# Attention plus FP4 FFN: the QKV and FFN stage cut into pieces at the ends of attention steps

### What does this kernel compute?

```python
xn = layernorm(x)
# attention
qkv = (xn @ W_qkv.T + b_qkv).reshape(B, T, 16, 24)          # q, k, v of 8 columns each
att = softmax(q @ k.T / sqrt(8))                             # per batch and head, 1024 x 1024
a   = (att @ v).reshape(B, T, 128) @ W_out.T + b_out
# FFN, fp4(.) = blockwise quantise and dequantise, scale = max|block| / 6
gate, up = fp4(xn) @ fp4(w_gate).T, fp4(xn) @ fp4(w_up).T
f   = fp4(silu(gate) * up) @ fp4(w_down).T
out = x + a + f
```

### Which lines change?

The kernel is rewritten around one loop of 268 steps, S = -12 to 255, that every engine runs through in order. Ahead of it stand only the layer norm and QKV of batch 0, with a short way through DRAM for the first heads, and the rounding of the weights and of the first x chunk. The row maxima of step S + 12, the scores and exponentials of step S and the product with the values of step S - 2 are as before. The rest (the weights' turns, QKV of the other six chunks, the FFN of all eight, one every 28 steps, and the projections of all but the last batch) is cut into pieces with fixed step numbers, each done at the end of its step by the engine in question. Pieces that end in `bank` or in `slot` (the double banks, renamed) take a turn in the same rotation as the scores or the row scores. The rounding arithmetic moves from VectorE to GpSimd but for maxima, reciprocals and bit masks; SiLU becomes half of gate x (1 + tanh(gate / 2)), with the tanh and two copies on ScalarE and the products on GpSimd. The down projection is added straight from PSUM by VectorE, 128 columns at a time.

```diff
--- before.py
+++ after.py
...
+FFN_AT, FFN_EVERY = -4, 28
+def ffn(c):
+    return FFN_AT + FFN_EVERY * c
+QKV_AT = {2: 3, 3: 13, 4: 69, 5: 77, 6: 125, 7: 133}
+NORM_AT = {2: -1, 3: 9, 4: 64, 5: 69, 6: 120, 7: 128}
+KPART_AT = {2: 6, 3: 16, 4: 72, 5: 80, 6: 128, 7: 136}
+QPART_AT = {2: 8, 3: 21, 4: 77, 5: 85, 6: 133, 7: 141}
+BIAS_AT = {0: 13, 1: 14, 2: 24, 3: 22, 4: 94, 5: 96, 6: 150, 7: 152}
+def proj(c):
+    return 64 * (c // 2 + 1) + 21 + c % 2 * 4
+WEIGHT_STEP = {-7: 0, -5: 1, -3: 2}
+XNT_STEP = {at: c for c, at in QKV_AT.items()}
+K_STEP = {at + 2: c for c, at in QKV_AT.items()}
...
+XQT_STEP = {ffn(c): c for c in range(CHUNKS)}
+GATE_STEP = {ffn(c) + 2 + 4 * k: (c, k) for c in range(CHUNKS) for k in range(CT)}
+UP_STEP = {ffn(c) + 4 + 4 * k: (c, k) for c in range(CHUNKS) for k in range(CT)}
+HQT_STEP = {ffn(c) + 37 + 2 * k: (c, k) for c in range(CHUNKS) for k in range(CT)}
+DOWN_STEP = {ffn(c) + 38 + 2 * k: (c, k) for c in range(CHUNKS) for k in range(CT)}
+PROJ_STEP = {proj(c) + 2 * n: (c, n) for c in range(CHUNKS - 2) for n in range(2)}
+RING_STAGES = (WEIGHT_STEP, XNT_STEP, K_STEP, Q_STEP, V_STEP, XQT_STEP, GATE_STEP, UP_STEP, HQT_STEP)
+SLOT_STAGES = (DOWN_STEP, PROJ_STEP)
+EARLY_TURNS = 8
...
+def score_turn(S, k):
+    return EARLY_TURNS + 4 * S + k + sum(s < S for stage in RING_STAGES for s in stage)
+def ring_turn(S):
+    return EARLY_TURNS + 4 * max(S + 1, 0) + sum(s < S for stage in RING_STAGES for s in stage)
+def qkv_turn(c, j):
+    return 2 * j + c if c < 2 else ring_turn(QKV_AT[c] + 2 * j)
+def unit_turn(S, a):
+    return 2 * (S - S0) + a + sum(s < S for stage in SLOT_STAGES for s in stage)
+def slot_turn(S):
+    return 2 * (S + 1 - S0) + sum(s < S for stage in SLOT_STAGES for s in stage)
...
+            def store_first_parts(c, qk, done):
+                for part, n, j in (Q_RUNS, K_RUNS)[qk]:
+                    dst = first_dram[qk, c, j:j + n, :, :].rearrange("j r t -> r j t")
+                    src = qk_p[0:32, c, qk, 0:n, :] if qk else qk_p[0:32, c, qk, part:part + 1, :].to_broadcast([32, n, CW])
+                    sp.dma_start(dst, src).then_inc(done, 16)
...
+            def round_blocks(a, b):
+                nc.gpsimd.tensor_scalar(b, b, 0.75 * 2.0 ** 22, 1.25 * 2.0 ** 22, ALU.mult, ALU.add).then_inc(pool_step, 1)
+                pool.wait_ge(pool_step, steps.one())
+                nc.gpsimd.tensor_tensor(a, a, b, ALU.add).then_inc(pool_step, 1)
+                pool.wait_ge(pool_step, steps.one())
+            def unround_blocks(a, b):
+                nc.gpsimd.tensor_tensor(a, a, b, ALU.subtract).then_inc(pool_step, 1)
+                pool.wait_ge(pool_step, steps.one())
...
+            def gated(c, k):
+                pool.wait_ge(ring_read, ring_turn(ffn(c) + 4 + 4 * k) + 1)
+                t, g, u = th[:, k, :], gate[:, k, :], up[:, k, :]
+                nc.gpsimd.tensor_tensor(t, t, g, ALU.mult).then_inc(pool_step, 1)
+                pool.wait_ge(pool_step, steps.one())
+                nc.gpsimd.tensor_tensor(t, t, g, ALU.add).then_inc(pool_step, 1)
+                pool.wait_ge(pool_step, steps.one())
+                nc.gpsimd.tensor_tensor(u, t, u, ALU.mult).then_inc(h_ready, 1)
...
+            def scale_h(c):
+                pool.wait_ge(h_recip, c + 1)
+                if c:
+                    pool.wait_ge(ring_filled, ring_turn(ffn(c - 1) + 43) + 1)
+                nc.gpsimd.tensor_scalar(h_sc[:, 3, :], h_sc[:, 2, :], BELOW_ONE, 1.0, ALU.mult, ALU.mult).then_inc(pool_step, 1)
+                pool.wait_ge(pool_step, steps.one())
+                nc.gpsimd.tensor_tensor(blocks(flat(ha[:, :, :])), blocks(flat(up[:, :, :])),
+                                        spread_scale(h_sc[:, 3, :], HB), ALU.mult).then_inc(h_scaled, 1)
+            def round_h(c):
+                pool.wait_ge(h_binade, c + 1)
+                round_blocks(flat(ha[:, :, :]), flat(hb[:, :, :]))
+            def quantise_h(c):
+                unround_blocks(flat(ha[:, :, :]), flat(hb[:, :, :]))
+                nc.gpsimd.tensor_tensor(blocks(flat(ha[:, :, :])), blocks(flat(ha[:, :, :])),
+                                        spread_scale(h_sc[:, 1, :], HB), ALU.mult).then_inc(hq_ready, 1)
...
+            for S in range(S0, NS):
+                if S % BT == 4 and 0 <= S // BT + 1 < 2 * GROUPS:
+                    max_parts(S // BT + 1)
+                if S >= 0 and S % STEPS == 2 and S // STEPS + 1 < GROUPS:
+                    group_values(S // STEPS + 1)
+                for c in range(CHUNKS):
+                    o = S - ffn(c)
+                    if o in (5, 9, 13, 17):
+                        gated(c, (o - 5) // 4)
+                    if o == 21:
+                        h_scales(c)
+                    if o == 25:
+                        scale_h(c)
+                    if o == 29:
+                        round_h(c)
+                    if o == 33:
+                        quantise_h(c)
+                    if c + 1 < CHUNKS:
+                        if o == 1:
+                            x_scales(c + 1)
+                        if o == 9:
+                            scale_x(c + 1)
+                        if o == 21:
+                            quantise_x(c + 1)
+                    if c >= 2:
+                        if S == NORM_AT[c]:
+                            if c == 2:
+                                pool.wait_ge(rstd_ready, 2)
+                            normalise(c)
+                        if S == KPART_AT[c]:
+                            parts(c, 1)
+                        if S == QPART_AT[c]:
+                            parts(c, 2)
+                    if S == BIAS_AT[c]:
+                        add_bias(c)
+                    if c < CHUNKS - 2 and S == proj(c) - 7 + c % 2 * -2:
+                        attended(c)
         @block.vector
         def _(dve):
...
+            def row_maximum(S, a):
+                m = S + LEAD
+                half, n = m // BT % 2, m % BT * 2 + a
+                p, i, t = head_of(m, n)
+                col, turn = p * 8 + i * 4 + t, unit_turn(S, a)
+                dve.wait_ge(slot_filled, turn + 1)
+                nc.vector.tensor_reduce(mx[:, half, col:col + 1], slot[turn % 2][:, :], AX_X, ALU.max).then_inc(slot_read, 1)
...
+            def add_ffn(S, c, k):
+                turn, t = slot_turn(S), c * CT + k
+                dve.wait_ge(bias_added, c + 1)
+                dve.wait_ge(slot_filled, turn + 1)
+                nc.vector.tensor_tensor(x_all[:, t, :], slot[turn % 2][:, 0:P], x_all[:, t, :], ALU.add).then_inc(slot_read, 1)
...
+            for S in range(S0, NS):
+                if S + LEAD < NS:
+                    for a in range(2):
+                        row_maximum(S, a)
+                if S in DOWN_STEP:
+                    add_ffn(S, *DOWN_STEP[S])
+                if S in PROJ_STEP:
+                    add_projection(S, *PROJ_STEP[S])
+                if (S + LEAD) % BT == BT - 1 and S + LEAD < NS:
+                    turn_maxima(S)
+                if S == S0 + 2:
+                    reciprocal_stds(rest, 2)
+                for c in range(CHUNKS):
+                    o = S - ffn(c)
+                    if o == 20:
+                        h_maxima(c)
+                    if o == 23:
+                        h_reciprocals(c)
+                    if o == 28:
+                        h_binades(c)
+                    if c + 1 < CHUNKS:
+                        if o == 0:
+                            x_maxima(c + 1)
+                        if o == 3:
+                            x_reciprocals(c + 1)
+                        if o == 12:
+                            x_binades(c + 1)
+                if S % STEPS == 6 and 0 <= S // STEPS - 1 < GROUPS - 1:
+                    reciprocals(S // STEPS - 1)
...
+            def evacuate_gate(S, c, k):
+                turn = ring_turn(S)
+                act.wait_ge(ring_filled, turn + 1)
+                wait(act, h_ready, (c - 1) * CT + k + 1)
+                nc.scalar.activation(th[:, k, :], bank[turn % 3][:, 0:FF], ACT.Tanh, scale=0.5)
+                nc.scalar.activation(gate[:, k, :], bank[turn % 3][:, 0:FF], ACT.Copy).then_inc(ring_read, 1)
+            def evacuate_up(S, c, k):
+                turn = ring_turn(S)
+                act.wait_ge(ring_filled, turn + 1)
+                wait(act, h_scaled, c)
+                nc.scalar.activation(up[:, k, :], bank[turn % 3][:, 0:FF], ACT.Copy, scale=0.5).then_inc(ring_read, 1)
...
+            for S in range(S0, NS):
+                if S >= 0:
+                    exponentials(S)
                 if S >= BT and S % BT == PV_LAG - 1:
+                    evacuate_sums(S // BT - 1)
+                if S in WEIGHT_STEP:
+                    evacuate_weights(S, WEIGHT_STEP[S])
+                if S in XNT_STEP:
+                    evacuate_xn(XNT_STEP[S])
+                if S in K_STEP:
+                    evacuate_qk(K_STEP[S], 1)
+                if S in Q_STEP:
```

(126 more changed lines are left out.)

1204 lines of the change are left out of this document (556 added, 648 removed).

### What did one profiled run look like?

How to read it: one execution, slowest core, us unless ns; L and a number is a source line. 1 busy time by engine, 2 the same in 40 slices (tenths; PEclk the granted TensorE clock), 3 DMA queues, 4 the chain that set the end, 5 groups by cost and what they waited for, 6 DMA issues and landing times.

```text
span 955.7 us, 13539 instructions
## 1 busy us (share of the span) xinstructions
PE 787.0 (82%) x4765; PEld 242.1 (25%) x4765; DVE 842.9 (88%) x860; ACT 636.7 (67%) x1270; POOL 190.8 (20%) x232
## 2 busy tenths in 40 slices
PE   0636667656799999999999999999999999999877
PEld 0324444434311111111111111111111111112323
DVE  7899999998899999999999999999999999996132
ACT  0524444431178888888888888888888888888421
POOL 5367667664210000000000000000000000000000
PEclk9967877777579999999999999999999999999655
DMA  4033111112101010220202202021120221203510
GB/s 130 26 109 93 49 59 53 51 57 66 35 2 45 27 47 16 48 44 28 47 16 48 45 27 48 16 48 43 29 48 16 48 44 28 47 17 81 121 45 22
DMA packets 52983, 44.61 MB, mean 47 GB/s; under 512 B 19920, under 2 KB 41776, under 8 KB 52924
## 3 DMA queue, kind: packets, MB, share of 16 engines
q1 hardware_dynamic: 52924, 43.84, 18.4%
HBM read 20.20 MB, written 23.58 MB: 46 GB/s over the span
## 4 chain that ended last, share of the span: by engine, by line
DVE 48%; PE 37%; issue 9%; ACT 3%; DMA 2%; DVEq 1%; SPq 1%; POOL 0%; POOLq 0%; ACTq 0%
DVE mx L613 29%; PE obank L916 15%; PE mxbank L878 13%; PE bank L903 5%; DVE late L576 3%; DVE probs L215 3%; DVE probs L209 2%; DVE probs L213 2%; ACT probs L775 2%; PE mxbank L942 2%; DVE amax_h L196 1%; DMA late<-rden_dram 1%; ACT o_e L782 1%; PE bank L827 1%; DVE amax_h L198 1%
## 5 line engine op out<-in xcount | busy, mean ns | idle before, releaser
L613 DVE TENSOR_REDUCE mx<-mxbank 128x1 f32<-128x1024 f32 x512 | 600.6, 1217 | 37.9 <-PE mxbank L878 31.5
L775 ACT ACTIVATE probs<-bank 128x512 f32<-128x512 f32 x1024 | 534.9, 603 | 130.5 <-PE bank L903 129.5
L903 PE MATMUL bank<-qst,kst 51*128 51x512 bf16 x1024 | 344.6, 392 | 2.6 <-ACT probs L775 1.2
L878 PE MATMUL mxbank<-kst,qst 48*128 48x512 bf16 x1024 | 307.7, 391 | 38.8 <-DVE mx L613 23.5
L916 PE MATMUL obank<-probs,v_g 128*32 128x512 f32 x2048 | 280.8, 621 | 18.4 <-issue 9.5
L878 PEld LDWEIGHTS mxbank<-kst,qst 48*128 48x128 bf16 x1024 | 59.9, 94 | 361.7 <-DVE mx L613 327.5
L903 PEld LDWEIGHTS bank<-qst,kst 51*128 51x128 bf16 x1024 | 76.3, 94 | 87.6 <-ACT probs L775 78.4
L477 POOL TENSOR_TENSOR mrow<-mxT,zero 128x32 bf16<-128x32 f32 x32 | 8.1, 252 | 413.7 <-DVE mxT L621 413.7
L916 PEld LDWEIGHTS obank<-probs,v_g 128*32 128x32 f32 x2048 | 41.3, 109 | 83.1 <-issue 68.2
L836 PE MATMUL bank<-ident,late 128*128 128x128 f32 x32 | 8.4, 414 | 52.0 <-DVE late L576 52.0
L736 ACT ACTIVATE late<-bank 128x512 f32<-128x512 f32 x8 | 4.8, 598 | 53.5 <-PE bank L836 53.5
(11 more groups left out here) (102 smaller groups left out, 597.6 us busy)
## 6 DMA issues: line engine op xcount, KB each, us to landing
stacks_dram<-qk_p SPq DMA_DIRECT2D x96, 128.0 KB
o_dram<-o_e SPq DMA_DIRECT2D x30, 256.0 KB, 2.1
kst<-stacks_dram SPq DMA_DIRECT2D x32, 192.0 KB, 4.0
qst<-stacks_dram SPq DMA_DIRECT2D x32, 192.0 KB, 4.2
x_all<-in_x SPq DMA_DIRECT2D x4, 512.0 KB, 6.1
out_y<-res SPq DMA_DIRECT2D x8, 256.0 KB, 2.9
rowmax_dram<-mrow SPq DMA_DIRECT2D x96, 8.0 KB
late<-o_dram SPq DMA_DIRECT2D x3, 512.0 KB, 5.7
```

Source lines behind the costliest of these rows:

```text
L613: nc.vector.tensor_reduce(mx[:, half, col:col + 1], mxbank[n % 2][:, :], AX_X, ALU.max).then_inc(max_read, 1)
L775: nc.scalar.activation(probs[:, S % PSLOTS, k % 2 * 2 + 1 - k // 2, :], bank[n % 3][:, :], ACT.Exp, scale=SCALE).then_inc(probs_ready, 1)
L878: m = nc.tensor.matmul(mxbank[n % 2][:, s * 512:(s + 1) * 512], qst[64 * p:64 * p + KROWS, par, half, i, t * P:(t + 1) * P], kst[64 * p:64 ...
L903: nc.tensor.matmul(bank[n % 3][:, :], kst[rows, par, st // CT, i, st % CT * P:(st % CT + 1) * P], qst[rows, par, half, i, :], start=True, ...
```

### How long did it take before?

| | |
|---|---|
| time, median of 3 | 951.49 us |
| profiled execution: its time, its span | 957.55 us, 955.7 us |
| busy in the span: TensorE, VectorE, ScalarE, GpSimd | 787.0, 842.9, 636.7, 190.8 us |
| costliest group: VectorE row maxima, 512 of 128 x 1024 | 600.6 us, 1217 ns each |
| exponentials on ScalarE, 1024 of 128 x 512 | 534.9 us, 603 ns each |
| chain that ended last | VectorE 48%, TensorE 37%, issue 9% |

### Did it help?

Change in run time: -12.6%.

The changed kernel takes 832.94 us (median of four runs, 829.98 to 833.54), the kernel before 952.66 us in the same runs. The ratio is 0.8735, with a 95% interval from 0.8701 to 0.8769: 12.6% faster. The forecast was 836 us.

What follows compares the result with a forecast made beforehand. Attention's row maxima on VectorE set the pace: 48 us start, 654 us of steps and about 22 us tail make 724 us, plus about 112 us for pieces: 836 us, 8 times in 10 between 795 and 885.

Steps and rivals of the forecast that it cites:

- first row maxima at 48 us: Start of the kernel: one batch's layer norm and QKV, the way through DRAM and weight rounding come first, until 48 us.
- 268 steps at 2.44 us: Attention loop: two row maxima of 1217 ns set each step at 2.44 us, 654 us in all.
- 112 us for the pieces: Loop: what the added pieces cost on TensorE and VectorE together beyond the 724 us, about 112 us.
- a tail of 22 us: End of the kernel: only the last batch's projections are left, about 22 us.
- about 65 us of TensorE's matmuls beyond its free 7%: TensorE in the loop: some 110 us of added work, of which the free 7% of 654 us absorbs about 45.
- two thirds of 70 us of VectorE's work: VectorE in the loop: maxima, masks, reciprocals and additions come to about 70 us, of which two thirds should show.
- gate and up at 38 us: TensorE's gate and up matmuls: about 38 us for 32 tiles at full clock.
- all pieces at 110 us: TensorE: gate, up, QKV, turns, down and output projections together some 110 us.
- GpSimd's extra work fits: GpSimd in the loop: about 50 to 60 us of work per chunk, against some 75 us for its 28 steps.
- ScalarE's did not fit into every step: ScalarE in the loop: the forecast claimed that its extra 80 us fits into its free 14%.
- the 50 to 60 us forecast: GpSimd's work per chunk in the loop, with a 128x1408 product at 4.5 us: about 50 to 60 us.
- the way to a slower kernel: GpSimd's products and small row-maxima steps queue, 105 us per chunk, not 60; ends near 980 us; slower at all 0.04.

### Why was the prediction right, and which step of it was not?

**The time.** Forecast 836 us, measured 832.94. Its four terms against the trace: first row maxima at 48 us, measured 40.5 us; 268 steps at 2.44 us, 654 us, the floor set by two maxima of 1.217 us, which stood unchanged; 112 us for the pieces, measured 125 us as what is left (from 40.5 us to the end of the last exponential at 819.4 us it is 779 us, less 654); a tail of 22 us, measured 12.3 us. The errors are -7.5, +13 and -9.7 us, and they cancel.

**The main cause: the serial first stage went off the path.** The first exponential started at 71.9 us and not at 265.7 us, 194 us sooner, while the 256 steps grew by 72 us and the tail shrank by 2: 124 us in all by the profiled runs. The loop's balance holds a gain of 36 us that the forecast counted only roughly, in a shorter tail: the last nine steps of the kernel before had carried the projections at 6.60 us a step, with the granted clock at 0.50 from a 3.10 us wait of TensorE on; now these steps take 2.56 us. The other 247 steps grew by 108 us.

**The failed step: what the pieces cost.** The forecast priced them by the work they bring, about 65 us of TensorE's matmuls beyond its free 7% and two thirds of 70 us of VectorE's work. That the size came near is luck: the reason was wrong, and the matmuls were sized too small, gate and up at 38 us where they took 57.0 us, all pieces at 110 us where the FFN's alone took 107.8 us. With the FFN's matmuls cut to 16 columns, 41 us less in their groups on TensorE, the kernel took 830.2 us; with the FFN's matmuls in bf16, 53 us less for gate, up and down, 829.5 us; with ScalarE's FFN reads cut 835.2 us; with GpSimd's FFN work on h cut 829.0 us. Without the FFN it took 746.4 us. And with the FFN's pieces hollow on all four engines (16 columns, so that the FFN is not computed), but each keeping its turn in the banks and its waits, it still took 812.8 us. So 66 of the FFN's 86 us are the price of turns, waits and the fixed time of the hollow instructions, which were not told apart, and 20 us are that of work and of a better clock in the hollow kernel (0.964 in the mean against 0.953). 37 us lie in the 32 steps that hold a down product: it takes one of two double banks, so the next row scores must wait until VectorE has read the bank just filled, 1.7 us from row scores to row scores against 0.40 us without the FFN, whether TensorE computes in that time (full pieces) or idles for 1.13 us of it (hollow ones). Of the remaining 29 us, 9 lie in the 106 steps that hold no piece on TensorE and 8 in the 28 with a turned h alone; 3.4 are a later start of its first exponential, in part because it fills tiles ahead of the loop; the causes were not taken apart further.

**TensorE's busy share was read as its load.** At 92.54 of 100 us before and 98.09 after, TensorE looked full. The Trainium skill, "Perfetto Trace Analysis", section "Identifying the Most-Contended Engine", says that matmul busy time is no good measure of how close TensorE is to its roofline, since pipelined instructions look smaller in the trace. This case agrees that the share misleads, though here it overstated the load: with the FFN's matmuls in bf16 TensorE was busy 34 us less (706.1 of 740.0) and the kernel gained 3 us. What the loop waits for is in part a ring of waits. In the last steps, without maxima and pieces, the ring is score, product with the values (0.99 us), next score, exponential, and the score that needs the bank again, 2.39 us a turn. In mid-loop the chain goes through the product, the row scores and VectorE's maxima, hardly through the exponentials (2.2%). Doing that product in two halves raised TensorE's time for it by a fifth and made the kernel faster, 808.4 us with a ratio of 0.850 (0.846 to 0.855) to the kernel before, against 0.874 (0.870 to 0.877) for the changed kernel; VectorE's waits for row scores fell from 73.9 to 44.0 us and ScalarE's for scores from 127.8 to 39.1 us. That scores come sooner behind a shorter block fits these waits; a better clock can be at most some 9 of the 25 us (an estimate: half of the 18.6 us less that it spent at a granted clock of 0.50).

**ScalarE and GpSimd.** That GpSimd's extra work fits was right: with its FFN work on h cut away, the time stayed. ScalarE's did not fit into every step: with its FFN reads cut, steps with a gate piece fell from 3.25 to 2.86 us and those with a turned h from 3.05 to 2.81 us, but steps with a down product grew (gate and down from 3.42 to 3.66 us), and in the sum nothing was won. GpSimd was busy 380.8 us in all, 48 us for each of the eight chunks, a little under the 50 to 60 us forecast (its 128x1408 product, priced at 4.5 us, took 2.6), and the way to a slower kernel, 105 us of GpSimd's time per chunk, did not come near.

**What the forecast did not price: the substitutions.** Without either of them the rewrite would have kept only a part of its 12.6%. With SiLU as an activation of its own in the loop the kernel took 914.8 us, 82 us more and 4.0% under the kernel before: 64 further table loads of 1283 ns, and 91.7 us of the steps at a granted clock of 0.50 against 22.6. The Trainium skill, "ScalarE: Activation LUTs", section "Table sets: the hidden batching unit", lists tanh in the set of exp and advises to batch by set; the traces agree for tanh, with two loads in the whole run, where SiLU brought one before each use and one behind it. With the rounding back on VectorE it took 887.5 us, 6.7% under the kernel before, 55 us more for 45.6 us of work. Both undone together was not run.

**What stays open.** Why the down products and projections cost 9 us more in the middle of a step than at its end, with the product with the values in halves. Why steps with a down product grow when the other pieces are cut. Whether VectorE's pieces alone cost anything was not tried by itself.

### What carries over to other kernels?

Work moved into a loop's gaps can be paid for in turns more than in engine time: count, for each rotation of banks, how many reads the next tenant must wait for with the extra piece in it. Empty the pieces and keep their waits, to see which of the two it is. And before a busy engine is called full, follow one period of the chain: if it closes into a ring of waits, try to shorten the longest block in it. Here that gained 25 us, and 34 us less of TensorE's busy time 3 us.

### What did the runs show of the hardware?

- VectorE's maxima from PSUM kept 1217 ns with GpSimd busy for 6 or for 63 of 100 us. Its operations on SBUF did not always keep theirs. At the start of the changed kernel two of them end within 0.3 us of the GpSimd addition that began 0.4 or 0.7 us before them (VectorE first, then GpSimd; start, length):

```profile
28.39 2.20 DVE L702 TENSOR_SCALAR x_sc<-x_sc 128x32 f32<-128x32 f32 x1
...
31.35 2.65 DVE L709 TENSOR_SCALAR xb<-xa 128x512 int32<-128x512 int32 x1
```

```profile
28.01 2.54 POOL L493 TENSOR_TENSOR ha<-ha,hb 128x1120 f32<-128x1120 f32 x1
30.63 3.09 POOL L497 TENSOR_TENSOR ha<-ha,hb 128x1120 f32<-128x1120 f32 x1
```

  The mask of 128x512 took 2.65 us, until 34.00, with GpSimd's addition until 33.72; six such masks between 60 and 270 us of the kernel before took 427 ns in the mean. That GpSimd holds them up is a reading of these times, not tried by a run.
- The same 128x1408 addition took 1625 ns on VectorE and 3.17 us on GpSimd, and still the kernel was 55 us faster with the rounding on GpSimd.
- With the probabilities and values in bf16 TensorE's granted clock was 0.81 in the mean, against 0.95, though the engine's busy share from 500 to 600 us was still 87%. In the changed kernel itself the clock fell to 0.50 at 507.5, 541.7 and 702.1 us, for 3.4, 3.4 and 6.8 us, each time within 1.6 us behind a wait of TensorE, of 1.94, 1.58 and 1.74 us. But waits of 1.65, 1.65 and 1.58 us, at 205, 371 and 622 us, brought no fall, and the hollow kernel's 32 waits of 1.12 to 1.18 us none.
